# Softplus kept in its PSUM bank, identity products in TensorE's planned gaps, and new ranks for the list scheduler

**Profiler page.** One profiled execution on the slowest core, in us unless ns is written; L12 is line 12 of the kernel. 1 busy time (PEld: TensorE's weight loads), 2 busy tenths in 40 slices (PEclk: granted clock), 3 DMA queues, 4 the chain that ended last, 5 costly groups with the idle time before them and its releaser, 6 DMA issues. The chain is left out here.

```text
span 1299.5 us, 17178 instructions
## 1 busy us (share of the span) xinstructions
PE 1142.9 (88%) x5352; PEld 904.0 (70%) x5352; DVE 963.9 (74%) x1713; ACT 637.8 (49%) x1677; POOL 601.2 (46%) x490
## 2 busy tenths in 40 slices
PE   4679666798596689899999999899999999999897
PEld 2457544586485568677778788678878877777686
DVE  4998999999999999999996469894343444444443
ACT  6654665567776334568764264564451123333210
POOL 3774368685788779679871139770000000000000
PEclk9779868798799889999999999899999999999899
DMA  3664134443266555457662466663336443331263
GB/s 121 216 221 150 62 114 141 123 139 127 88 198 193 160 175 165 144 174 212 206 184 97 110 194 205 194 191 110 115 124 167 155 142 110 109 109 62 84 202 103
DMA packets 105434, 191.55 MB, mean 147 GB/s; under 512 B 11648, under 2 KB 42368, under 8 KB 105088
## 3 DMA queue, kind: packets, MB, share of 16 engines
q1 hardware_dynamic: 91520, 177.42, 44.1%
q10 hardware_dynamic: 13824, 13.05, 3.1%
HBM read 176.33 MB, written 14.09 MB: 147 GB/s over the span
## 5 line engine op out<-in xcount | busy, mean ns | idle before, releaser
L2052 DVE TENSOR_TENSOR_SCAN scan_banks<-scan_banks,h_end,drive 128x256 f32<-128x256 f32 x480 | 336.2, 740 | 5.9 <-POOL drive L2363 2.8
L2363 POOL TENSOR_TENSOR drive<-w0T,bc_rows 128x512 f32<-128x512 f32 x128 | 164.3, 1292 | 84.2 <-DVE scan_banks L2052 57.4
L2410 POOL TENSOR_TENSOR stats_b<-stats_b,neg_half 128x2 f32<-128x2 f32 x12 | 8.3, 692 | 404.4 <-DVE stats_b L2208 241.0
L2407 POOL TENSOR_TENSOR sum<-sum,state 128x512 f32<-128x512 f32 x144 | 185.2, 1287 | 20.8 <-DVE state L2064 19.1
L2363 POOL TENSOR_TENSOR drive<-w1T,bc_rows 128x512 f32<-128x512 f32 x128 | 163.8, 1285 | 50.7 <-DVE scan_banks L2052 32.4
L1489 PE MATMUL score_banks<-state,ident 128*128 128x256 f32 x384 | 127.2, 485 | 57.1 <-DVE state L2064 30.0
L2064 DVE TENSOR_TENSOR state<-scan_banks,bc_rows 128x512 f32<-128x512 f32 x240 | 162.1, 677 | 1.5 <-POOL sum L2407 0.7
L1489 PEld LDWEIGHTS score_banks<-state,ident 128*128 128x128 f32 x384 | 87.3, 241 | 94.5 <-DVE state L2064 45.1
L1664 PE MATMUL work_bank<-probsT,kv 128*128 128x256 f32 (+1 forms) x552 | 134.3, 367 | 4.2 <-ACT probsT L1971 3.7
L1781 ACT ACTIVATE scan_banks<-delta1T,a 128x256 f32<-128x256 f32 x256 | 111.9, 473 | 19.6 <-DVE state L2064 17.2
L1781 ACT ACTIVATE scan_banks<-delta0T,a 128x256 f32<-128x256 f32 x256 | 110.9, 470 | 14.2 <-DVE state L2064 11.7
(11 more groups left out here) (211 smaller groups left out, 2221.3 us busy)
## 6 DMA issues: line engine op xcount, KB each, us to landing
bc_rows<-bc_rows SPq DMA_DIRECT2D x256, 256.0 KB, 3.6
streamed_w<-in_w_head SPq DMA_DIRECT2D x64, 384.0 KB, 5.1
expert_w<-in_w_moe SPq DMA_DIRECT2D x52, 384.0 KB, 4.7
kv_past<-kv ACTq DMA_DIRECT2D x48, 256.0 KB, 3.6
kv<-in_w_moe SPq DMA_DIRECT2D x32, 384.0 KB, 4.1
kv<-kv_past SPq DMA_DIRECT2D x16, 768.0 KB, 4.7
kv<-kv_past SPq DMA_DIRECT2D x16, 512.0 KB, 3.8
streamed_w<-in_w_moe SPq DMA_DIRECT2D x16, 384.0 KB, 4.3
```

Source lines behind the costliest of these rows:

```text
L2052: done = e.engine.tensor_tensor_scan(states, decays, drive[g % len(drive)][:, i, 0:size], h_end[layer][:, n, kt:kt + 1], ALU.mult, ALU.add)
L2363: self.tt(drive[g % len(drive)][:, :, 0:size], w_of(layer, c)[:, PAIR * half:PAIR * (half + 1), 0:size], rows_of(g, c, 0), ALU.mult).then_ ...
L2407: self.tt(to, so_far, slot_of(c, layer, k), ALU.add).then_inc(added, 1)
```

**Old kernel.**

| | us |
|---|---|
| three runs, median (lowest to highest) | 1292.06 (1291.02 to 1292.77) |
| the profiled execution, its own time | 1301.05 |
| its span | 1299.5 |
| busy: TensorE, VectorE, ScalarE, GpSimd | 1142.9, 963.9, 637.8, 601.2 |
| mean granted TensorE clock, of full speed | 0.94 |

**Task.**

```python
x = layernorm(x + mamba0(x))      # selective scan, 32 states x 256 channels
x = layernorm(x + ffn0(x))        # silu(x Wg) * (x Wu) Wd, hidden 704
x = layernorm(x + mamba1(x))      # 512 inner channels, conv of 4 taps, 16 states
x = layernorm(x + block1(x))      # 16 heads x 128 causal attention, then top-6 of 16 experts + a shared one

# both scans, over tokens t:
delta = softplus(dt @ W_dt + b_dt)
h[t]  = exp(delta[t] * A) * h[t-1] + delta[t] * u[t] * B[t]
y[t]  = sum_n h[t, n] * C[t, n] + D * u[t]
```

**Modification.** Three edits are made together.

1. **Softplus.** The tiles move: |x|, its exponential, the rounding correction and the logarithm are all written into the bank that held the input (`es`, `ls`), x into `hid`, and 1+e into `s`. ScalarE does Relu first. Ln now overwrites the bank, so it waits for `softplus_x` to have read it (`sp_rest`). The old `softplus_sum` is split into `softplus_min` and `softplus_sum`, the second a stage of its own. The bank is given back after `softplus_min` and no longer after Relu. Three of VectorE's four steps now have one operand in PSUM and one in SBUF; the last has both in SBUF.
2. **Identity products.** Where TensorE's planned clock lies over 0.9 us behind the start of the part that is emitted next, `keep_busy` puts products of the identity with itself (128x128, float32) ahead of it, into a bank that is free. There are 325 of them in 81 places.
3. **Planner.** All `RANKS`, `EARLIER` and `PE_PACE` have new numbers.

```diff
-EARLIER = {'pe': 0.0, 'dve': 0.0, 'act': 0.0, 'pool': 0.4, 'sp': 0.5}
-PE_PACE = (262, 1.24), (450, 1.1), (700, 1.03), (1000, 1.01)
+EARLIER = {'pe': 0.1, 'dve': 0.0, 'act': 0.1, 'pool': 0.2, 'sp': 1.3}
+PE_PACE = (262, 1.08), (450, 1.04), (700, 1.01)
+IDLE_FROM, IDLE_SHARE, IDLE_STEP = 0.9, 0.65, 0.3
...
-    "scans": {"dve": (-0.05, -1.5, -1.5, -0.7, -1.3, -1.1, -1.25, -1.3)},
+    "scans": {"dve": (-1.5, -1.5, -1.5, -1.4, -1.2, -1.4, -1.25, -0.75)},
...
         if p.engine == engine:
+            if clock[engine] and start - clock[engine] > IDLE_FROM:
+                free = [b for b in range(5) if busy_until.get(b, start) <= clock[engine]]
+                p.keep_busy(start - clock[engine], free)
             stage.run()
...
+            def keep_busy(self, idle, free):
+                if free:
+                    if free[0] in self.free:
+                        self.e.wait_value(*self.free[free[0]])
+                    for _ in range(int(IDLE_SHARE * idle / IDLE_STEP)):
+                        self.matmul(shared[free[0]][:, 0:P], ident[:, :], ident[:, :], start=True, stop=True)
...
-                b = self.take(("dt", c), sp_relu[0], c)
+                b = self.take(("dt", c), sp_min[0], c)
...
+        def softplus_of(c, g):
+            b = bank_of("delta", c, g - 1) if g else bank_of("dt", c)
+            return by_tile(b[:, 0:2 * SIZES[c]], SIZES[c]), hid[:, 0:2, 0:SIZES[c]], by_tile(s[:, 0:KD * SIZES[c]], SIZES[c])
...
             def softplus_abs(self, c, g):
-                xs, es, us = hid[:, 0:2, 0:size], hid[:, 2:4, 0:size], by_tile(s[:, 0:KD * size], size)
+                es, xs, us = softplus_of(c, g)
...
                 for k in range(2):
-                    self.activation(es[:, k, :], b[:, k * size:(k + 1) * size], ACT.Abs,
-                                    bias=bias[k]).then_inc(sp_abs[layer].sem, 1)
+                    self.activation(xs[:, k, :], es[:, k, :], ACT.Relu, bias=bias[k]).then_inc(sp_relu[layer].sem, 1)
+                for k in range(2):
+                    self.activation(es[:, k, :], es[:, k, :], ACT.Abs, bias=bias[k]).then_inc(sp_abs[layer].sem, 1)
                 e.wait_ge(sp_abs[layer], c, 2 * half + 1)
                 self.activation(es, es, ACT.Exp, scale=-1.0).then_inc(sp_exp[layer].sem, 1)
                 e.wait_ge(sp_exp[layer], c, half)
                 self.activation(us, es, ACT.Copy, bias=1.0).then_inc(sp_plus1[layer].sem, 1)
-                for k in range(2):
-                    self.activation(xs[:, k, :], b[:, k * size:(k + 1) * size], ACT.Relu,
-                                    bias=bias[k]).then_inc(sp_relu[layer].sem, 1)
...
             def softplus_log(self, c, g):
                 e.wait_ge(sp_plus1[layer], c, half)
+                e.wait_ge(sp_rest[layer], c, half)
                 self.activation(ls, us, ACT.Ln).then_inc(sp_ln[layer].sem, 1)
...
             def softplus_x(self, c, g):
                 e.wait_ge(sp_plus1[layer], c, half)
-                self.stt(es, us, 1.0, es, ALU.subtract, ALU.subtract).then_inc(*self.order.tick())
+                self.stt(es, us, 1.0, es, ALU.subtract, ALU.subtract).then_inc(sp_lost[layer].sem, 1)
                 e.wait_ge(sp_relu[layer], c, 2 * half + 1)
-                self.settle()
-                self.tt(xs, xs, es, ALU.subtract).then_inc(*self.order.tick())
+                e.wait_ge(sp_lost[layer], c, half)
+                self.tt(xs, es, xs, ALU.subtract).then_inc(sp_rest[layer].sem, 1)
+
+            def softplus_min(self, c, g):
+                e.wait_ge(sp_ln[layer], c, half)
+                self.stt(us, us, 1.0, ls, ALU.subtract, ALU.min).then_inc(sp_min[layer].sem, 1)
 
             def softplus_sum(self, c, g):
-                e.wait_ge(sp_ln[layer], c, half)
-                self.stt(ls, us, 1.0, ls, ALU.subtract, ALU.min).then_inc(*self.order.tick())
-                self.settle()
                 wait_unit(e, decayed, c - 1 if layer else c - 2, layer)
                 e.wait_ge(w_ready[layer], c - 1 if layer else c - 2, half)
-                self.tt(to, xs, ls, ALU.add).then_inc(delta_ready[layer].sem, 1)
+                e.wait_ge(sp_rest[layer], c, half)
+                e.wait_ge(sp_min[layer], c, half)
+                self.tt(to, ls, xs, ALU.subtract).then_inc(delta_ready[layer].sem, 1)
```

More of the change, by code:

```diff
@@ L505, in first @@
             yield Stage(partial(p.project_dt, c), (pe(size, size),), (("dbc", c),), (("dt", c),), ("dt", c),
-                        until=("read", "dt", c))
-            yield from self.softplus(c, 0, ("dt", c), ("dt", c))
+                        until=("min", c, 0))
+            yield from self.softplus(c, 0, ("dt", c))
     def normalize(self, c, j):
@@ L555, in between @@
             yield Stage(partial(p.project_delta, c, g), (pe(size, size),), (("ts", c),), (("delta_mm", c, g),),
-                        ("delta", c, g), until=("read", "delta", c, g))
-            yield from self.softplus(c, 1 + g, ("delta_mm", c, g), ("delta", c, g))
+                        ("delta", c, g), until=("min", c, 1 + g))
+            yield from self.softplus(c, 1 + g, ("delta_mm", c, g))
         for g in range(2):
@@ L1573, in project_delta @@
                 self.e.wait_ge(ts_ready, c)
-                b = self.take(("delta", c, g), sp_relu[1], c, 2 * g + 1)
+                b = self.take(("delta", c, g), sp_min[1], c, g)
                 for i in range(2):
```

101 lines of the change are left out of this document (53 added, 48 removed).

**Outcome.** Faster: a run takes 1.1% less time than it did.

| | us |
|---|---|
| before, median of 4 runs (lowest to highest) | 1292.41 (1291.02 to 1293.61) |
| changed, median of 4 runs (lowest to highest) | 1277.89 (1277.55 to 1278.29) |
| ratio, with its 95% interval | 0.9888 (0.9871 to 0.9905) |
| changed, the profiled execution: its own time, its span | 1277.78, 1276.5 |

The change makes the kernel 14.5 us faster, 1.1%. The profiled execution of before is some 8 us above its median, that of the changed kernel is at its median, so the two traces differ by 23 us where the runs differ by 14.5. Another profiled execution of before, one of the experiments, took 1300.27 us. Where two traces are compared, the text says how far a profiled execution lies from its median if that is more than about a microsecond.

The account below looks back on a forecast made before the run. VectorE was taken to bound the kernel up to head 15 of chunk 1, TensorE behind it. The terms -10.8 + 4 - 1 - 3 = -10.8 us from the 1292.06 median gave 1281 us, range 1266 to 1296.

Parts of the forecast that it names:

- VectorE's softplus, -10.8: Ahead of the split, thirty softplus steps with one PSUM operand fall from 31.2 to 20.4 us, so 10.8 us go.
- The fourth step keeps both operands in SBUF and its median of 1.6 us: VectorE's last softplus step was forecast to stay as slow as before, above 1.1 us in the changed profile.
- The start, +4: Before the first scan, reordered softplus and chunk 1's later dt delay it 5 to 7 us; net cost taken as 4.
- the stall at 27.98: A 1.60 us stall while ScalarE was at chunk 1's softplus, forecast to vanish and give back part of the start's delay.
- The identity products in the first part, 0: Up to head 15 of chunk 1, TensorE has slack, so filled idle stretches or faster products there gain nothing.
- The clock is the gain: Rival, 1262 us, chance 0.03: TensorE bounds the first part too, its missing clock worth some 20 us beyond the sum.
- The second part, -1 and -3: Behind the split: 1 us from a faster router at chunk 3's experts, 3 us from the gap in chunk 2's attention.
- The gap of the earlier trace rows: TensorE's 3.69 us wait at 816.61 for a softmax in chunk 2's attention; 3 of 7 us taken as gained.
- The ranks, neutral: The planner's new ranks leave the split and instruction counts nearly unchanged, so they were taken as neutral in the sum.
- The identity products did not hold VectorE up: Rival, 1301 us, chance 0.13: TensorE stays at its low clock through chunk 0's first scan and VectorE falls behind.
- Ln's table load does wait for VectorE: Rival, 1292 us, chance 0.10: ScalarE stands still in each softplus, scans run dry and 11 us are back.
- the 10 that would have made it wrong: Sign of error: VectorE's idle time ahead of the split grows by 10 us, through waits for TensorE or ScalarE.

**Why the prediction was right, and where it was not.**

The forecast was 1281 us and the median is 1277.9; the sum was -10.8 us and the difference is -14.5. The right total hides one missing term of about -6 us and others that nearly cancel, so that it lies within 4 us is in part luck.

- **VectorE's softplus, -10.8.** Right in mechanism and size. The steps fell to 691, 692 and 678 ns, and at a fixed order this is worth 11.9 us by the ratios with identity products and 10.6 without. The step that failed is the smaller one behind it, "The fourth step keeps both operands in SBUF and its median of 1.6 us": in the first part it went from 13.6 to 8.1 us. The kernel with softplus in SBUF shows that the new order did it, not the operands (8.1 us there too). Groups of VectorE from 0 to 686 us, of before:

```profile
L2107 DVE TENSOR_TENSOR delta1T<-hiddenT 128x512 f32<-128x512 f32 x6 | 7.9, 1324 | 0.2
L2107 DVE TENSOR_TENSOR delta0T<-hiddenT 128x512 f32<-128x512 f32 x4 | 5.7, 1432 | 0.1
```

- **The start, +4.** The first scan was forecast at 24.8 to 26.8 and came at 24.36, delta at 18.76 for 18.8. The price of the identity products ahead of chunk 1's dt was right and inside their cover. But the delay does not reach the end of chunk 0's first scan: its last scan, the 64th, started at 84.5 and 84.8 us in the two traces of before, at 84.0 in the new order with SBUF operands and no identity products, at 85.0 in the changed kernel without them, and at 81.8 with them. The two softplus steps moved out of the scans and the stall at 27.98 give 3.0 us of it back; where the rest was won was not traced. By that scan the term should have been near 0.
- **The identity products in the first part, 0.** This is the step that failed: "TensorE's first part has slack, so a product made faster or an idle stretch filled is worth nothing there by itself". Three comparisons say otherwise: -11.3 us in the old order, -5.8 by the ratios in the new one (10.1 in the traces, all of it within the first 341 us), and -4.5 with softplus in SBUF. TensorE's work is not what bounds this part, but VectorE needs its results soon: sums that free a `state` buffer, scores, and gates of the feed-forward layer lie on chains from VectorE to VectorE, and at the low clock such a link is 0.8 to 0.9 us longer. VectorE was idle for 46.8 us up to head 15 of chunk 1, and 8.2 of these go with the identity products. "The clock is the gain" was the rival with a chance of 0.03. A gain from the clock was there, at a quarter to a little over half of its 20 us, but not for its reason: TensorE has slack there and does not bound the part.
- **The second part, -1 and -3.** The nine, two and nine identity products at chunk 3's experts bought nothing. TensorE's timeline there, of the changed kernel:

```profile
1190.03 2.17 PE L1493 MATMUL score_banks<-ident 128*128 128x128 f32 x18
1194.01 0.66 PE L1498 MATMUL scan_banks<-ident,hn 128*128 128x128 f32 x4 [1.81 <-ACT hn L1931]
...
1195.60 1.89 PE L1484 MATMUL work_bank<-w_router,hT 128*128 128x16 f32 x8 [0.48 <-ACT hT L1944]
1197.32 2.05 PE L1484 MATMUL score_banks<-hT,expert_w 128*128 128x256 f32 x4
```

  The idle stretch is 1.81 us and not 3.82, and still the router takes 1.89 and the products 2.05, as in the earlier trace rows; from 1195 to 1202 us the granted clock is 0.53, as it was in the earlier trace rows. From the end of VectorE's step behind head 15 of chunk 3 to the end of the span it is 85.4 us, before 84.3. The gap of the earlier trace rows is gone: TensorE's waits for `probs` behind 690 us are 2.4 us in all where one was 3.7, and the kernel without identity products and with softplus in SBUF has the same 2.4, so it is the new order and stages that did it. The forecast took 3 us for this gap; the stretch from head 15 of chunk 1 to that of chunk 2, which holds it, went from 269.6 to 260.9 us with order and stages alone. TensorE's busy time behind head 15 of chunk 1 is 589.1 us in before and 582.2 in that kernel, with 14 fewer records. So the second part gave more than was forecast, and not by its identity products.
- **The ranks, neutral.** True only of the whole (+1.9 us for order and stages, with softplus in SBUF and no identity products), in which some 9 us won behind the split stand, by an estimate from the total and the traces, against about as much lost ahead of it. The reason given, that the split and the counts stay, was no reason: with the same counts the numbers alone cost 19.7 us, and the stages of softplus without them 58.6. What the text left out was how long the bank is held.
- **The rivals.** The identity products did not hold VectorE up: a record of 128 columns took 0.15 us at the start and the clock rose. Ln's table load does wait for VectorE (1.69 us at the start, 5.7 us over seven times), but VectorE's idle time from 50 us to the split is 34.7 us for 28.3, short of the 10 that would have made it wrong. That sign was a mixture: the order alone adds 10.5 us, and the identity products take 8.6 away.

The terms by the ratios, adding one edit after another: order and stages +1.9, operands -10.6, identity products -5.8, in all -14.5 us. Each difference of two ratios is uncertain by some 2 to 4 us, and in another sequence the last two are -11.9 and -4.5.

**The faster version.** With 499 identity products the kernel takes 1272.75 us, 5 us less than the changed one and 20 less than before. It differs by two numbers, `IDLE_FROM` and `IDLE_SHARE`.

**What to carry to other kernels.**

Before a filled gap or a faster instruction on an engine with slack is priced at nothing, follow the chains that leave the critical engine and come back: here a kernel with VectorE 96% busy still gained 5 to 11 us from identity products on TensorE. They are worth trying in two or three amounts, since they are cheap to vary and the largest amount was not the best in either order. When a buffer is held longer, ask who takes it next in the order: the same softplus edit saved 27 us with the new numbers and cost 59 with the old ones.

**What the runs showed of the hardware.**

- A VectorE step with both operands in SBUF is not slow by itself: `delta0T` takes 682 ns in the mean in the changed kernel where it took 1432, with the same kinds of operands. At 28.38 us of the changed kernel the delay is on the other side: GpSimd's product takes 1.56 us beside such a step, where the median of this product is 1.27.

```profile
28.14 0.68 DVE L2136 TENSOR_TENSOR delta0T<-sT,hiddenT 128x512 f32<-128x512 f32 x1
28.38 1.56 POOL L2392 TENSOR_TENSOR drive<-w0T,bc_rows 128x512 f32<-128x512 f32 x1 [1.21 <-DVE scan_banks L2075]
```

  The Trainium skill, page "SBUF — State Buffer", section "Who interferes with whom", calls the port between the two an exclusive lock; the trace agrees in so far as one of the two is delayed here, and which one it is changes from place to place.
- An idle stretch cut from 3.82 to 1.81 us left the clock behind it at 0.53. The Trainium skill, page "TensorE: Matmul & The Clock Gate", section "Why this matters for your kernels", advises against idle gaps between bursts; the whole program agrees (0.94 to 0.98 with 325 products, and faster), and so does the place at 95 us (0.58 behind 2.38 us of idle time, 1.00 with seven identity products in the gap), while at chunk 3's experts half of the gap filled bought nothing.
- The profiled executions of before took 1301.05 and 1300.27 us, 7 to 9 us above the median of its other runs, while those of the changed kernel and of the ten others lie within 3 us of the medians of theirs. Its other runs reach as high (1300.74 and 1300.89, both at 0.944 of the clock). What makes one execution of before hold a higher clock than another was not found.
